# Attention product taken step by step beside the recurrent products; last feed-forward in two halves

### Which function is being tuned?

```python
def step(h, xs):
    xzt, xrt, xht = xs
    z = sigmoid(xzt + h @ U_z + vz)
    r = sigmoid(xrt + h @ U_r + vr)
    hh = tanh(xht + r * h @ U + vh)
    return (1.0 - z) * h + z * hh
...
x = x + cumsum(h_all @ W.T + bias)              # attn
y = (x * ys) @ weight * d                        # cond; ys, d depend on the sequence
xk = mu_k * y + (1 - mu_k) * y_prev              # y_prev: one time step earlier
xr = mu_r * y + (1 - mu_r) * y_prev
x = x + sigmoid(xr @ W_r.T) * (square(relu(xk @ W_k.T)) @ W_v.T)
```

### Which lines change?

The attention product is taken for one step (`attend`), between the update product of the next step and its candidate, so the four 16-bit products of a step run in a row; before, reset and update stood together and the candidate stood apart, with 32-bit work between. Its result is added to a tile `att` into which the input is loaded (`take_attended`, VectorE); the eight-step history is gone except for window 0 (`first_attn`). ScalarE makes the residual tile from `att` (`keep_x2`); `style` becomes one operation a tile. The last window's feed-forward works on two halves of four steps (256 columns) that take turns; the first half's input is prepared during the last recurrence. The orders of VectorE, ScalarE, GpSimd and of the loads are rearranged accordingly.

```diff
+            def attend(g, s):
+                n = attended(g, s)
+                wait(pe, a_taken, n - 1)
+                pe.wait_ge(h_hi, steps(g, s))
+                step_product(ps_a, "attn", now_parts, h_ready, steps(g, s), a_acc)
...
+            def step_products(g, s):
+                reset_update(g, s)
+                if s > 0:
+                    attend(g, s - 1)
+                elif g > 1:
+                    attend(g - 1, STEPS - 1)
+                else:
+                    weights_split(pe, "attn")
+                    first_attn()
+                candidate(g, s)
...
-                reset_update(g, 0)
-                attn(q)
+                step_products(g, 0)
                 hidden_proj(g)
-                candidate(g, 0)
-                cond(q, 0, every, first=first)
-                cond(q, 1, front, first=first)
-                reset_update(g, 1)
-                cond(q, 1, back, first=first)
-                cond(q, 2, front, first=first)
-                candidate(g, 1)
-                cond(q, 2, back, first=first)
-                cond(q, 3, every, first=first)
-                reset_update(g, 2)
+                cond(q, 0, every, first)
+                cond(q, 1, every, first)
+                step_products(g, 1)
+                cond(q, 2, every, first)
+                cond(q, 3, every, first)
+                step_products(g, 2)
...
             def final(q):
-                attn(q, gru=False)
-                for m in every:
-                    cond(q, m, every, gru=False)
-                for k in every:
-                    key(q, k, every, last=True)
-                for m in every:
-                    gate(q, m, every, last=True)
-                for m in every:
-                    value(q, m, every, last=True)
+                last_cond(q, 0)
+                attend(q, STEPS - 1)
+                last_key(q, 0)
+                last_cond(q, 1)
+                last_gate(q, 0)
+                last_key(q, 1)
+                last_gate(q, 1)
+                last_value(q, 0)
+                last_value(q, 1)
...
+            def take_attended(g, s):
+                n = attended(g, s)
+                dve.wait_ge(a_acc, n)
...
+                dve.scalar_tensor_tensor(at_step(att, s), ps_a, unscale[:, i:i + 1], at_step(att, s), ALU.mult, ALU.add)\
+                    .then_inc(a_taken, 1)
```

More of the change, by code:

```diff
@@ L163, in products, with attended, parts, half_of @@
             return STEPS * g + s
+        def attended(g, s):
+            return STEPS * (g - 1) + s + 1
+        def parts(h, m):
+            return KT * h + m + 1
+        def half_of(a, m, h):
+            return a[:, m, h * HALF_N:(h + 1) * HALF_N]
+        def half_bank(m):
+            return ps[m][:, 0:HALF_N]
         def over_time(a):
@@ L241, in load_res, with load_att, store_out @@
             def load_res(g, m):
-                wait(sp, out_stored[m], 16 * g)
                 sp.dma_start(x2[:, m], x[g][:, m]).then_inc(res_in[m], 16)
+            def load_att(g, m):
+                if isinstance(g, int) and g == 1:
+                    sp.wait_ge(acc["attn"], KT)
+                else:
+                    sp.wait_ge(xs_done, tiles(g - 1, m))
+                    sp.wait_ge(x2_done, tiles(g - 1, m))
+                sp.dma_start(att[:, m], x[g][:, m]).then_inc(att_in[m], 16)
+            def store_out(q, m):
+                sp.wait_ge(out_ready, tiles(q, m))
+                sp.dma_start(out[q][:, m], x2[:, m]).then_inc(out_stored[m], 16)
             def load_split(name, home, j):
@@ L280, in _, with window @@
             store_split("key")
-            def window(g, gru=True, proj=True, first=False, last=False):
+            def window(g, first=False):
                 q = g - 1
+                for m in range(KT):
+                    load_att(g, m)
                 if first:
@@ L286, in window @@
                     store_split("gate")
-                    store_split("value")
-                elif not last:
+                else:
                     for j in range(KT):
@@ L296, in window @@
                     load_split("value", HOME["value"], KT - 1)
[L297 to L323, removed]
@@ new lines, in next_x, with next_z @@
+                def next_x(j):
+                    sp.wait_ge(kact_ready, tiles(q, j))
+                    load_raw(g + 1, j)
+                def next_z(j):
+                    sp.wait_ge(acc["value"], tiles(q, j))
+                    load_split("w_z", HOME["w_z"], j)
+                if first:
+                    sp.wait_ge(split_stored["gate"], 16)
+                next_r(0)
+                next_r(1)
+                next_x(0)
+                next_x(1)
+                next_r(2)
+                next_x(2)
@@ new lines, in window @@
+                next_x(3)
+                if first:
+                    store_split("value")
+                next_r(3)
+                if first:
+                    sp.wait_ge(split_stored["value"], 16)
+                next_z(0)
+                next_z(1)
+                next_z(2)
+                store_out(q, 0)
+                store_out(q, 1)
+                next_z(3)
+                store_out(q, 2)
+                store_out(q, 3)
+                for j in range(KT):
+                    sp.wait_ge(acc["rproj"], tiles(g + 1, j))
+                    load_split("cond", HOME["cond"], j)
@@ new lines, in window, with last_window @@
+                for j in range(KT):
+                    sp.wait_ge(acc["zproj"], tiles(g + 1, j))
+                    load_split("key", HOME["key"], j)
+            def last_window(g):
+                q = g - 1
+                for m in range(KT):
+                    load_att(g, m)
+                for j in range(KT):
+                    sp.wait_ge(acc["hproj"], tiles(g, j))
+                    load_split("gate", HOME["w_h"], j)
+                for j in range(KT):
+                    sp.wait_ge(acc["cond"], tiles(q, j))
+                    load_split("gate", HOME["gate"], j)
+                for j in range(KT - 1):
+                    sp.wait_ge(key_used, (KT - 1) * q + j + 1)
+                    load_split("value", HOME["value"], j)
+                sp.wait_ge(acc["key"], tiles(q, KT - 1))
+                load_split("value", HOME["value"], KT - 1)
+                for j in range(KT):
+                    sp.wait_ge(acc["gate"], tiles(q, j))
+                    load_split("cond", HOME["cond"], j)
+                sp.wait_ge(acc["value"], tiles(q, KT - 1))
+                for j in range(KT):
+                    load_split("key", HOME["key"], j)
+                for m in range(KT):
+                    store_out(q, m)
@@ L339, in _, with final @@
+            def final(q):
+                for j in range(KT):
+                    sp.wait_ge(last_acc["cond"], parts(1, j))
+                    load_split("value", HOME["cond"], j)
+                for h in range(2):
+                    for m in range(KT):
+                        sp.wait_ge(last_out, parts(h, m))
+                        sp.dma_start(half_of(out[q], m, h), half_of(att, m, h)).then_inc(out_stored[m], 16)
             window(1, first=True)
@@ L341, in _ @@
                 window(g)
-            window(WINDOWS - 1, proj=False)
-            window(WINDOWS, gru=False, proj=False, last=True)
+            last_window(WINDOWS - 1)
+            final(WINDOWS - 1)
             for m in range(KT):
-                sp.wait_ge(out_stored[m], 16 * WINDOWS)
+                sp.wait_ge(out_stored[m], 16 * (WINDOWS + 1))
         @block.tensor
@@ L470, in cond, with key @@
                         pe.wait_ge(xs_ready, tiles(q, KT - 1))
[L471 to L474, removed]
+                    pe.wait_ge(taken["hproj"], tiles(q + 1, m))
                     if not first:
-                        arrived("cond", HOME["cond"], m, q, not gru)
+                        arrived("cond", HOME["cond"], m, q)
                 by_rows("cond", rows_of(homes[HOME["cond"]]), a_parts, m, ks)
[L479 to L484, removed]
+            def key(q, k, first=False):
+                pe.wait_ge(xk_ready, tiles(q, k))
+                if not first:
+                    arrived("key", HOME["key"], k, q)
+                for m in range(KT):
                     if k == 0:
@@ L489, in key @@
                         mm.then_inc(acc["key"], 1)
-                if k < KT - 1 and ms[-1] == KT - 1:
+                if k < KT - 1:
                     mm.then_inc(key_used, 1)
[L493 to L503, removed]
@@ L517, in window, with gate, value @@
-            def window(g, proj=True, first=False):
+            def gate(q, m, first=False):
+                if m == 0:
+                    pe.wait_ge(xr_ready, tiles(q, KT - 1))
+                pe.wait_ge(taken["key"], tiles(q, m))
+                if not first:
+                    arrived("gate", HOME["gate"], m, q)
+                by_rows("gate", rows_of(homes[HOME["gate"]]), x_parts, m, range(KT))
```

(250 more changed lines are left out.)

368 lines of the change are left out of this document (204 added, 164 removed).

### What did one profiled run look like?

One profiled execution on the slowest core, in us unless ns is written; L12 is line 12 of the kernel. 1 busy time (PEld: TensorE's weight loads), 2 busy tenths in 40 slices (PEclk: granted clock), 3 DMA queues, 4 the chain that ended last, 5 costly groups with the idle time before them and its releaser, 6 DMA issues.

```text
span 2023.6 us, 56563 instructions
## 1 busy us (share of the span) xinstructions
PE 1988.6 (98%) x24720; PEld 1631.7 (81%) x24720; DVE 1249.3 (62%) x2184; ACT 567.8 (28%) x1092; POOL 451.6 (22%) x446
## 2 busy tenths in 40 slices
PE   8999999999999999999999999999999999999988
PEld 8878878788887878878788787878878788787856
DVE  5777566475765656556475664756656565664753
ACT  3234132141322323123141331413223131231413
POOL 0113104032140311304032040321303122040321
PEclk9999999999999999999999999999999999999989
DMA  7221724345253443524436143452534436243431
GB/s 294 106 105 64 260 65 152 112 130 182 70 166 100 142 151 95 184 78 137 136 118 195 62 155 109 136 168 74 172 95 143 146 97 196 68 140 129 158 95 63
DMA packets 82144, 265.60 MB, mean 131 GB/s; under 512 B 9233, under 2 KB 9361, under 8 KB 79506
## 3 DMA queue, kind: packets, MB, share of 16 engines
q1 hardware_dynamic: 81938, 262.32, 40.1%
HBM read 232.93 MB, written 29.36 MB: 130 GB/s over the span
## 4 chain that ended last, share of the span: by engine, by line
PE 90%; DVE 6%; ACT 1%; issue 1%; DMA 1%; SPq 0%; POOL 0%; DVEq 0%; ACTq 0%; POOLq 0%
PE ps L351 22%; PE ps L353 21%; PE ps L352 21%; PE ps_r L358 8%; PE ps_c L358 8%; PE ps_z L358 8%; DVE hist L1042 1%; DMA raw<-x 1%; DVE work L1039 1%; DVE raw L1114 0%; DVE yy L1126 0%; DVE work L1011 0%; DVE home L1182 0%; PE ps_z L591 0%; DVE x_parts L1082 0%
## 5 line engine op out<-in xcount | busy, mean ns | idle before, releaser
L351 PE MATMUL ps<-x_parts,home 128*128 128x512 f32 (+1 forms) x1072 | 420.4, 392 | 3.7 <-DVE x_parts L1082 2.5
L353 PE MATMUL ps<-x_parts,home 128*128 128x512 f32 (+1 forms) x1072 | 409.4, 382 | 0.0
L352 PE MATMUL ps<-x_parts,home 128*128 128x512 f32 (+1 forms) x1072 | 408.0, 381 | 0.0
L963 POOL TENSOR_TENSOR work<-work 128x256 f32<-128x256 f32 x127 | 101.8, 801 | 1272.8 <-ACT work L686 1272.8
L686 ACT ACTIVATE work<-work 128x256 f32<-128x256 f32 x254 | 105.9, 417 | 735.5 <-DVE work L1011 735.5
L351 PEld LDWEIGHTS ps<-x_parts,home 128*128 128x128 f32 x1072 | 203.0, 189 | 41.1 <-DVE x_parts L1082 2.9
L353 PEld LDWEIGHTS ps<-x_parts,home 128*128 128x128 f32 x1072 | 202.4, 189 | 39.9
L352 PEld LDWEIGHTS ps<-x_parts,home 128*128 128x128 f32 x1072 | 203.1, 189 | 36.1
L358 PEld LDWEIGHTS ps_r<-hist,w_u_r 128*128 128x128 f16 x6096 | 186.1, 98 | 41.5 <-issue 28.8
L351 PE MATMUL ps<-a_parts,home 128*128 128x512 f32 x512 | 209.9, 410 | 3.8 <-DVE a_parts L1082 3.8
L358 PEld LDWEIGHTS ps_c<-rh_parts,w_u_h 128*128 128x128 f16 x6096 | 185.0, 98 | 33.9 <-issue 31.9
(11 more groups left out here) (120 smaller groups left out, 2970.9 us busy)
## 6 DMA issues: line engine op xcount, KB each, us to landing
home<-kept_cond SPq DMA_DIRECT2D x60, 512.0 KB, 4.4
home<-kept_key SPq DMA_DIRECT2D x60, 512.0 KB, 4.7
home<-kept_gate SPq DMA_DIRECT2D x60, 512.0 KB, 3.8
home<-kept_value SPq DMA_DIRECT2D x60, 512.0 KB, 3.8
home<-kept_w_r SPq DMA_DIRECT2D x56, 512.0 KB, 4.1
home<-kept_w_z SPq DMA_DIRECT2D x56, 512.0 KB, 3.9
raw<-x SPq DMA_DIRECT2D x64, 256.0 KB, 4.3
x<-x SPq DMA_DIRECT2D x64, 256.0 KB, 5.8
```

The costliest lines, as they stand in the source:

```text
L351: pe.matmul(ps_tile, w(0, k, m), data[:, 0, k], start=first, stop=False, **group)
L352: pe.matmul(ps_tile, w(0, k, m), data[:, 1, k], start=False, stop=False, **group)
L353: return pe.matmul(ps_tile, w(1, k, m), data[:, 0, k], start=False, stop=last, **group)
L963: pool.tensor_tensor(kept, zg, state, ALU.mult).then_inc(zh_done, 1)
```

### How fast was the old version?

| | |
|---|---|
| time, median of 3 runs | 2026.71 us (2023.01 to 2028.24) |
| profiled execution: its time | 2025.44 us |
| profiled execution: its span | 2023.6 us |
| TensorE matmul busy | 1988.6 us (98%) |
| VectorE busy | 1249.3 us (62%) |
| ScalarE busy | 567.8 us (28%) |
| GpSimd busy | 451.6 us (22%) |
| share of TensorE in the chain that ended last | 90% |
| granted TensorE clock, mean | 0.994 |

### What was expected?

TensorE was taken to bound the kernel, waiting for others only at the two ends. The terms, -20 at the end, +4.5 in windows 2 to 15 and +9.2 in window 1, gave about -6 us: 2021 us, range 2010 to 2034.

### Did it help?

The edit hardly moved the run time (-0.22%).

The changed kernel takes 2021.29 us (median of 14 runs, 2016.04 to 2027.37), the kernel before 2026.45 us (median of 14 runs): a ratio of 0.9978 with a 95% interval of 0.9969 to 0.9988, so 0.2% faster, 5 us.

A forecast was written before the change was run, and what follows sets the result against it.

The forecast's parts named there:

- the loss of windows 2 to 14: Windows 2 to 15: each loses 0.3 us, 0.9 for eight step products less 0.6 for fewer switches; some 4.5 us.
- the loss of window 1: Window 1 keeps its whole-window product and gets seven step products besides: 9.8 us more, less 0.6.
- the gain at the end: After the last state product: style's first half starts at once, 13 us saved; later waits and low clock, 7 more.
- new waits between the halves: Last feed-forward: waits between its two halves, put at 3 us and allowed for in the 13 us saved.
- The switch: First wide matmul after a step product: 0.31 us against 0.23, so 0.08 us each; seven fewer a window give 0.6 us.
- a danger in the four products in a row: Recurrent steps: candidate's low input late from VectorE, 0.15 us on each of 120 steps, 18 us, making 2038 us; slower 0.26.

### Why was the prediction right, and which of its terms were not?

The time was forecast to the microsecond (2021, measured 2021.29), and the large terms had the right sign. That the sum fits so well is luck: the loss of windows 2 to 14 was some 9 us larger than forecast, the loss of window 1 was 5 us smaller, the gain at the end 3.5 us larger, and the start of the kernel, which had no term, took 1.6 us more for reasons that stay open.

**The cause of the gain.** Named as the end of the kernel, where the first half of the last feed-forward can start at once, for 20 us. Measured: the stretch behind the last recurrent product fell from 76.9 to 53.4 us, 23.5 us less. From 1980 to 2010 us TensorE was busy for 29.96 of 30 us, at a granted clock of 1.00, where the kernel before had waits of 3.56, 3.76, 1.37 and 2.51 us behind its last recurrent product and a mean clock of 0.80 to 0.90. The forecast allowed 3 us for new waits between the halves; those of the trace are 0.33 and 0.59 us. That the halves do more of it than attention taken beforehand was shown by putting the last feed-forward back in one piece: the stretch took 68 us and the whole kernel 2037.99 us, 0.5% slower than before the change. So some 15 us belong to the halves and some 9 to attention, whose 48 matmuls of 0.216 us (10.4 us) became one product of 1.40 us there.

**The loss in the windows: the step that failed.** The forecast had fourteen windows (2 to 15) lose 0.3 us each, some 4.5 us: 0.9 us for eight products of one step in place of one of eight steps, less 0.6 us for fewer switches from narrow to wide products. Windows 2 to 14 alone lost 13.2 us. The small slips in that sum (11.2 less 10.4 is 0.8, and sixteen stretches to eight is eight fewer, not seven) would have made it about 3 us. Two errors matter. The switch was priced at 0.08 us by the first wide start alone; step against step it costs 0.13 to 0.14, so a window without gaps is not 0.3 us longer but 0.2 shorter (122.29 against 122.50). And the run of four 16-bit products opens gaps in TensorE that the sum put at nothing: the windows are 15.9 us above thirteen times the shortest one (1605.7 less 1589.8). The profile lists 21 gaps with 11.8 us there; counted from start to start of the matmuls, with four shorter ones, they take 16.2 us, so they are the whole excess.

**What the gaps are.** The forecast saw a danger in the four products in a row, but for another reason: that VectorE would bring the candidate's input too late. In the gap followed up, that input was complete before the candidate began (961.94 against 962.29 us), and with a candidate that reads nothing of the gate chain 21 gaps with 15.3 us remained, most of them at the same matmuls. With 16 small matmuls put ahead of window 2 the recurring gaps moved by 16 matmuls within their product. With the candidate moved behind a wide tile, so that three products stand in a row, every one of these gaps vanished (that kernel took 2044.74 us, since its gate product then waited for VectorE in every window, 23.5 us in all). And in the changed kernel every gap lies at the same place of the instruction packets, 126.9 matmuls or a multiple of that from the others, and ends 1.2 to 1.65 us after a packet has landed. TensorE waits for its own next instructions: in four products it takes 192 matmuls and as many weight loads in 5.6 us, 68 instructions a microsecond, where a wide tile needs 24 in 2.7 us. Why those packets start late, no run shows.

**Window 1.** Forecast 9.2 us more for seven additional step products; measured 3.9. The kernel before had lost 3.9 us there to two waits of TensorE, 1.23 us for a weight being split and 2.67 us for a state:

```profile
186.31 0.50 PE L351 MATMUL ps<-x_parts,home 128*128 128x512 f32 x1 [1.23 <-DVE home L1182]
...
224.55 2.74 PE L358 MATMUL ps_r<-hist,w_u_r 128*128 128x64 f16 x48 [2.67 <-DVE hist L1042]
```

In the changed kernel both are gone, and one gap of 0.4 us that nothing released is all that is left: the extra products fill time in which TensorE had waited. The other 1.8 us of the difference stay open.

Main cause of the measured 5 us: 23.5 us gained behind the last state, some 15 by letting two halves of the last feed-forward cover each other's vector work and the last state's, and some 9 by attending the earlier steps beforehand. Of these, 17 us are given back in the windows, 13.2 of them in windows 2 to 14, where gaps in the instruction supply take 16 us and the fewer switches save less than 3.

### What carries over to other kernels?

Where a chain of products stands alone at the end of a kernel, two halves that take turns can be worth more than the fewer, longer instructions of one piece (here some 15 us), even at 6% more time per column (0.12 us for 256 against 0.227 for 512). Before many small matmuls are put in a row, count the instructions per microsecond, not only the columns; here a wide tile between the third product and the fourth was enough to keep the supply ahead. Gaps released by nothing, which recur at a fixed matmul but not in every pass of the same code, point to the instruction stream: put a few instructions ahead and see whether they move, and compare the ends of the gaps with the landings of the instruction queue's packets.

### What did the runs show of the hardware?

TensorE's instructions come over a DMA queue of their own: the kernel before shows 194 packets for 49440 matmuls and weight loads, the changed one 236 for 59904, so about 254 instructions a packet and 16.4 KB (3.87 MB by 236). At 68 instructions a microsecond (384 matmuls and weight loads of four small products in 5.6 us) a packet lasts 3.7 us, by estimate. In windows 2 to 14, runs of two such products (2.8 us, the kernel before) or three (4.2 us, the changed kernel with its fourth product moved behind a wide tile) passed without a gap; a run of four (5.6 us, the changed kernel and the ones with its four products in a row) stopped for 0.2 to 1.8 us, in some of the windows. All 22 gaps of the changed kernel in windows 2 to 15 ended 1.2 to 1.65 us after a packet of that queue had landed; the packets before them took 0.9 to 1.5 us, so they were not slow but late.

The Trainium skill, page "Runtime: NRT & Kernel Launch", section "Instruction fetch mechanics", says that each engine's instructions are streamed in blocks of 16 KiB, 256 instructions, and that the cost of crossing a block's boundary is mostly hidden. The size agrees with the packets of these traces; the hiding holds for the kernel before, with no gap in the windows, and fails for the changed one, with 21 gaps of 11.8 us. How the next block is asked for, and so why a packet starts late and a gap at one place varies in length (0.24 to 0.82 us at the same matmul), no run here shows.
